# The order of the last four tiles of maxima in each attention unit

### What does this kernel compute?

```python
scores = jnp.einsum('bhqd,bhkd->bhqk', Qr, Kr) * DH ** (-0.5)
scores = jnp.where(causal, jnp.finfo(scores.dtype).min, scores)
pattern = jax.nn.softmax(scores, axis=-1)
heads = jnp.einsum('bhqk,bhkd->bqhd', pattern, Vh).reshape(b, t, d)
...
x = x + s * g
```

### Which lines change?

`TILES` is built as a list of (block of queries, part of keys, width, pairs of heads) and then put in order by a list of indices. Tiles 16 and 17 are blocks of the last 128 queries against the first 512 keys (unmasked), tiles 18 and 19 the same queries against the last 512 keys (masked). The order of the last four becomes 17, 19, 18, 16 in place of 19, 17, 18, 16.

```diff
-TILES = [TILES[k] for k in (0, 4, 2, 3, 1, 5, 6, 12, 11, 9, 10, 7, 8, 14, 13, 15, 19, 17, 18, 16)]
+TILES = [TILES[k] for k in (0, 4, 2, 3, 1, 5, 6, 12, 11, 9, 10, 7, 8, 14, 13, 15, 17, 19, 18, 16)]
```

### Where does the old version spend its time?

One profiled execution on the slowest core, in us unless ns is written; L12 is line 12 of the kernel. 1 busy time (PEld: TensorE's weight loads), 2 busy tenths in 40 slices (PEclk: granted clock), 3 DMA queues, 4 the chain that ended last, 5 costly groups with the idle time before them and its releaser, 6 DMA issues. The chain is left out here.

```text
span 808.8 us, 14555 instructions
## 1 busy us (share of the span) xinstructions
PE 788.3 (97%) x5232; PEld 480.4 (59%) x5232; DVE 566.1 (70%) x1022; ACT 498.1 (62%) x686; POOL 410.7 (51%) x471
## 2 busy tenths in 40 slices
PE   9999999999999999999999999999999999999987
PEld 4678888888765455554555555555555555555544
DVE  5776545455687777777878777787777777777637
ACT  4566355463635777657677666677666677666472
POOL 3868678584643463321755433267462236745233
PEclk9999999999999999999999999999999999999999
DMA  9163444344441222333333452334344333445222
GB/s 320 72 198 104 157 156 157 105 138 148 171 115 47 54 79 71 88 107 94 107 115 108 110 170 93 94 107 131 120 108 145 97 103 95 130 126 166 74 83 73
DMA packets 61247, 95.71 MB, mean 118 GB/s; under 512 B 10552, under 2 KB 27640, under 8 KB 61176
## 3 DMA queue, kind: packets, MB, share of 16 engines
q1 hardware_dynamic: 59176, 92.42, 37.3%
q10 hardware_dynamic: 2000, 2.36, 0.9%
HBM read 57.54 MB, written 36.95 MB: 117 GB/s over the span
## 5 line engine op out<-in xcount | busy, mean ns | idle before, releaser
L1558 ACT ACTIVATE probs<-ps 128x1024 f32<-128x1024 f32 (+1 forms) x320 | 292.5, 938 | 98.9 <-PE ps L1385 96.8
L1679 DVE TENSOR_REDUCE mx<-ps 128x4 f32<-128x512 f32 (+1 forms) x192 | 215.7, 1133 | 60.4 <-PE ps L1362 39.3
L1243 POOL TENSOR_SCALAR_AFFINE_SELECT probs<-probs 128x256 f32<-128x256 f32 (+1 forms) x192 | 92.5, 485 | 258.1 <-ACT probs L1558 257.7
L1674 DVE CUSTOM_DVE_ANT_0 ps<-ps,tri 128x512 f32<-128x512 f32 (+1 forms) x256 | 154.3, 650 | 47.8 <-PE ps L1362 47.8
L1407 PE MATMUL ps<-probs,v_ones 128*32 128x512 f32 (+3 forms) x1584 | 157.0, 486 | 0.1
L1385 PE MATMUL ps<-q_s,k_s 64*128 64x512 f32 (+3 forms) x768 | 144.9, 402 | 7.0 <-DMA q_s<-shift 1.5
L1362 PE MATMUL ps<-k_s,q_s 48*128 48x512 f32 (+3 forms) x768 | 135.6, 383 | 3.9 <-DVE mx L1674 1.3
L1385 PEld LDWEIGHTS ps<-q_s,k_s 64*128 64x128 f32 x768 | 67.3, 184 | 110.5 <-issue 61.9
L1362 PEld LDWEIGHTS ps<-k_s,q_s 48*128 48x128 f32 x768 | 69.6, 185 | 63.1 <-ACT probs L1558 34.2
L393 POOL TENSOR_TENSOR a_sb<-a_sb,u_sb 128x512 f32<-128x512 f32 x64 | 83.3, 1308 | 45.2 <-ACT u_sb L366 23.0
L338 PE MATMUL ps<-xh,wug_hi 128*128 128x512 f32 x256 | 105.7, 413 | 0.4 <-DVE rot L890 0.4
(11 more groups left out here) (150 smaller groups left out, 1051.9 us busy)
## 6 DMA issues: line engine op xcount, KB each, us to landing
scr_qk<-kinds SPq DMA_DIRECT2D x64, 256.0 KB, 2.4
q_s<-scr_qk SPq DMA_DIRECT2D x64, 128.0 KB, 2.8
k_s<-scr_qk SPq DMA_DIRECT2D x64, 128.0 KB, 3.0
scr_heads<-o_raw SPq DMA_DIRECT2D x30, 256.0 KB, 2.1
scr_v<-v_st SPq DMA_DIRECT2D x16, 256.0 KB, 2.9
q_s<-scr_qk SPq DMA_DIRECT2D x64, 64.0 KB, 2.9
k_s<-scr_qk SPq DMA_DIRECT2D x64, 64.0 KB, 3.0
v_raw<-scr_v SPq DMA_DIRECT2D x16, 256.0 KB, 2.9
```

What stands on the lines that cost most here:

```text
L1243: pool.affine_select(out=part, in_=part, compare_op=ALU.is_ge, fill=0.0, base=0, pattern=pattern, channel_multiplier=-1).then_inc(cut, 1)
L1558: act.activation(probs[:, n % 2, p, :, 0:w], ps[:, bank:bank + 2, 0:w], ACT.Exp, scale=SCALE).then_inc(exp_ok, 1)
L1674: last = dve.tensor_tensor_reduce(part_of, part_of, sh.tri[:, CH - w:CH], 1.0, LOWEST, ALU.add, ALU.max, mx[:, v % 2, kind, h, i % TPC:i % ...
L1679: last = dve.tensor_reduce(out[:, :, pairs[0]:pairs[0] + n], ps[:, banks[0]:banks[0] + 2, 0:n * w].rearrange('p e (x k) -> p e x k', x=n), ...
```

### What were the times without the change?

| | |
|---|---|
| median of 3 executions | 811.64 us (810.72 to 814.78) |
| profiled execution, its time | 810.57 us |
| profiled execution, its span | 808.8 us |
| PE (TensorE) busy | 788.3 us, 97% |
| DVE (VectorE) busy | 566.1 us, 70% |
| ACT (ScalarE) busy | 498.1 us, 62% |
| POOL (GpSimd) busy | 410.7 us, 51% |
| L1679, unmasked reads, x192 | 215.7 us |
| L1674, masked reads, x256 | 154.3 us |
| PE L1362 (a tile) waiting for DVE L1674, 212 to 770 us | 1.3 us in 2 waits |

### What was expected?

TensorE, busy 97% of the span, was taken to bound the kernel; a hidden wait of 15 x 0.12 = 1.8 us at most, taken as 1.2 us, gave 810.4 us, range 808.0 to 812.4 us.

### What happened to the run time?

The kernel needs nearly the same time, 0.28% less.

The change made the kernel faster by about 0.3%. Over 22 executions each, the medians are 809.63 us against 811.47 us, 1.8 us apart. The means are 809.67 us against 811.93 us, without one execution of 1035.85 us before, an outlier. Their ratio is 0.9972 with a 95% interval of 0.9963 to 0.9980: 2.3 us, between 1.6 and 3.0. The profiled execution took 809.62 us, its span 807.9 us.

A forecast was written before the change was run, and what follows sets the result against it.

The forecast's parts named there:

- Bound by TensorE, with hidden waits: Whole span: TensorE busy 97%, matmuls back to back; the change pays or costs only where a VectorE read delays TensorE.
- The size of the wait: Ahead of tile two in the last round: TensorE stood 0.12 us for tile one's read, 0.40 against 0.28 us.
- The first read 0.25 us shorter: VectorE's read of tile one: unmasked 1.14 us, masked 1.39 us between starts; 0.25 us shorter removes the whole wait.
- The number of rounds: Fifteen of sixteen last rounds share this order: 15 x 0.12 = 1.8 us at most, taken as 1.2 us.
- The longer second read costs nothing: VectorE's second read, 0.25 us longer, moves second and third reads back some 0.15 us; 0.6 us of slack stays.
- The way to the other side: Other units: two masked reads in a row cost 0.25 us in 15 rounds, 3.75 us, 815.4 us; slower chance 0.05.

### Why was the prediction right, and where it was too small?

The main cause of the 2.3 us: in the last round of a unit, TensorE forms tile two in the PSUM banks of tile one, and stood until VectorE had read tile one. A masked first read, 1.40 us from start to end, ended 0.12 us too late; an unmasked one, 1.23 us, ends in time. That took 0.17 us from each of 14 of the 15 rounds that also hold scores, 2.4 us by the trace. Two runs isolate it, against 811.51 us for the kernel before beside them. With the order of before and the first tile read in the short form, the kernel took 809.9 us, ratio 0.9976 (0.9959 to 0.9992). With the order of after and the first tile read in the long form, it took 811.21 us, ratio 0.9999 (0.9985 to 1.0013).

The wait itself belongs to the banks. The Trainium skill, PSUM — Partial Sum Buffer, section "PSUM bank collisions raise a hardware error", has the rule to guard PSUM by bank, or by bank and quadrant, with a semaphore, because TensorE's writes and VectorE's reads of one may not meet. No run here let them meet. The traces show the guard at work: in every round shown tile two started after the read of tile one had ended, 0.06 us after it where it had to wait.

- **Bound by TensorE, with hidden waits: right.** A 0.12 us wait ahead of tile two was read from the distance of two starts, 0.40 us against 0.28 us. The distance fell to 0.28 us. The profile models where a matmul ends, and its end of the scores before the change (417.04 plus 0.45 us) lies behind the start of tile two at 417.44, so no idle time shows. The table of waits showed nothing of it: 1.3 us in 2 waits both before and after, in other places.
- **The size of the wait: too small.** The prediction took 0.12 us a round. The traces show 0.17 us, because the stretch from tile two to the first job of the feed-forward network behind it also fell, from 0.66 to 0.61 us. After a wait the first pair of matmuls took 0.33 us to the next pair, without one 0.28 us. Why it does is not shown. The comparison of 0.40 with 0.28 left that out, although the matmuls behind it stood in the same timeline.
- **The first read 0.25 us shorter: too much, without harm.** The 0.25 us was the difference of two distances between starts of reads, 1.39 and 1.14 us. What frees the banks is the end of the read. From start to end a masked read took 1.40 us and an unmasked one 1.23 us, so the banks came free 0.17 us sooner. That still covers the 0.12 us: tile two now starts 0.11 us behind the end of the read, where a waiting one started 0.06 us behind it. Some 0.05 us are to spare.
- **The number of rounds: discounted without ground.** It allowed for 15 rounds and then took two thirds of their sum, 1.2 us. In the trace 14 of the 15 showed the wait. The product is 14 x 0.17 = 2.4 us in place of 1.2 us. The exception is the fourth unit's, where TensorE had already stood for an earlier read of VectorE; this row of the trace before shows it, in brackets the idle time and its releaser:

```profile
347.64 0.44 PE L1385 MATMUL ps<-q_s,k_s 64*128 64x384 f32 x2 [0.29 <-DVE mx L1674]
```

  It lies between tiles one and two, so it delayed tile two's turn until its banks were free.
- **The longer second read costs nothing: right.** It was held that 0.6 us of slack would stay at the third read. In the trace after, that read ended at 422.24 and its banks were taken at 422.89, 0.65 us later. With both masked tiles first and the unmasked ones behind them (810.64 us, ratio 0.9990, 0.9974 to 1.0005), the stretch was as before to within 0.02 us.
- **The way to the other side, two masked reads in a row that hold back the banks of later tiles in other units: it did not come.** Outside the 15 stretches no wait of this kind appeared. It exists one place further on: with both masked tiles last (810.37 us, ratio 0.9994, 0.9978 to 1.0009), the read of tile four ended 0.17 us later behind the start of its tile, and the scores of the next round that need its banks waited in 14 units, 1.9 us in all, of which 1.2 us stayed.
- **The range, 808.0 to 812.4 us, held 809.63 us**, and the time stayed within 0.5% of before. The gain was forecast at 1.2 us and measured at 2.3 us: the way was right, the size about half.

### What carries over to other kernels?

Where TensorE is 97% busy and two tiles share PSUM banks, compare the distance between starts of the same shapes in different places of a round; a wait of 0.12 us was hidden here in a matmul whose end is modelled, and stood in no list of waits, and its follow-up in the next pair of matmuls belongs to it. Compare ends of reads, not distances between their starts, to see how much sooner banks come free. Put the shortest read where the banks are wanted again soonest, and the longest where a stretch of other work lies between. The last place of a round is a tight place too, for the work of the next round.

### What did the runs show of the hardware?

The granted clock of TensorE can fall in the middle of attention. In the trace after, it was at half speed, 1.2 GHz, near 258 us; in the trace before it was full there. The view gives busy time and clock by stretches (columns: stretch, its length, busy time of each engine, clock, DMA share, GB/s), here of after:

```profile
248.92:256.92 8.00, 6.38 (x38) 4.04 (x36) 6.16 (x14) 4.79 (x8) 0.79 (x2) 1.00 0.09 35
256.92:259.64 2.72, 2.72 (x8) 1.94 (x7) 1.73 (x7) 0.74 (x1) 2.65 (x5) 0.50 0.01 3
```

and of before, where the same matmuls lie 1.1 us earlier:

```profile
247.84:255.84 8.00, 6.39 (x37) 4.05 (x36) 6.16 (x14) 4.78 (x8) 0.77 (x2) 1.00 0.09 35
255.84:257.33 1.49, 1.49 (x8) 1.14 (x7) 1.49 (x7) 0.75 (x1) 1.42 (x3) 1.00 0.02 6
```

TensorE had been busy for 6.38 of 8 us ahead of the fall, and for 6.39 us ahead of the same matmuls where no fall came, so that share does not tell them apart. Nor do its pauses: the longest in those 8 us was 0.8 us in both. The matmuls of the second stretch took 2.72 us in place of 1.49 us, and the loss that stayed was 1.3 us. TensorE's timeline of after in it:

```profile
257.93 0.63 PE L338 MATMUL ps<-xh,wug_lo 128*128 128x512 f32 x1
258.36 0.63 PE L338 MATMUL ps<-xh,wug_hi 128*128 128x512 f32 x1
```

The starts of matmuls with 512 columns lie 0.43 us apart, against 0.23 us at full clock. The Trainium skill, TensorE: Matmul & The Clock Gate, section "Wait — 56ns, not 53.3ns?", has 426.7 ns for it at 1.2 GHz, and the trace agrees; at 2.4 GHz it has 215.7 ns, where the trace has about 230 ns with a new weight load ahead of each.

The fall stood at this place in three of six traces: after, the order of after with the long first read, and both unmasked tiles first. It was absent in before, the order of before with the short first read, and both masked tiles first. Those with tile 17 in first place are just those with the fall; six traces are too few to say that the order brings it. The mean clocks of the timed executions (0.9967 after, 0.9977 before, but 0.9970 for the order of before with the short first read, whose trace had no fall, and 0.9979 for the order of after with the long one, whose trace had it) do not settle it, and it stays open.
